# VectorE's patch-closing moves as maxima over an axis of length one, and two rows of transposes at other positions

**Trace summary.** The page is one execution under the profiler, slowest core; times in us unless marked ns, Lnnn a source line. Parts: engine busy times, 40 slices in busy tenths (PEclk is TensorE's granted clock), DMA queues, the critical chain, the costliest instruction groups (busy, mean ns, idle before and its releaser), DMA issues. The chain is left out here.

```text
span 3576.5 us, 94615 instructions
## 1 busy us (share of the span) xinstructions
PE 3116.6 (87%) x35984; PEld 2566.8 (72%) x35984; DVE 2487.3 (70%) x4274; ACT 1524.4 (43%) x2549; POOL 1766.4 (49%) x1051
## 2 busy tenths in 40 slices
PE   5999999999999999999947745888788878887888
PEld 4888888888888888888834434777677767676776
DVE  5777777777777777776667724666666676766666
ACT  2121121211212112121125635777777777777776
POOL 3566665556565565656630023445445534544543
PEclk9999999999999999999967766999899989999999
DMA  5002020120201102000058852333333433343332
GB/s 136 18 23 64 21 65 19 30 58 21 65 21 34 50 21 65 21 18 21 18 199 336 341 171 60 79 96 101 103 85 95 115 81 84 86 127 80 80 85 58
DMA packets 132095, 290.92 MB, mean 81 GB/s; under 512 B 28369, under 2 KB 64466, under 8 KB 130770
## 3 DMA queue, kind: packets, MB, share of 16 engines
q1 hardware_dynamic: 112338, 237.76, 23.4%
q10 hardware_dynamic: 18432, 33.56, 2.5%
q0 software_dynamic: 1152, 17.30, 1.1%
HBM read 202.82 MB, written 85.74 MB: 81 GB/s over the span
## 5 line engine op out<-in xcount | busy, mean ns | idle before, releaser
L469 DVE SCALAR_TENSOR_TENSOR prod<-filt,bf,xn 128x512 f32<-128x512 f32 x1024 | 760.8, 748 | 410.1 <-PE filt L531 402.2
L531 PE MATMUL filt<-x_hi,wf_lo 128*128 128x512 f32 x2304 | 907.3, 394 | 0.0
L531 PE MATMUL filt<-x_hi,wf_hi 128*128 128x512 f32 x2304 | 903.7, 392 | 4.1 <-POOL x_lo L227 4.1
L531 PE MATMUL filt<-x_lo,wf_hi 128*128 128x512 f32 x2304 | 901.9, 391 | 0.0
L293 ACT ACTIVATE fu_hi<-fused 128x512 fp32r<-128x512 f32 x128 | 81.0, 633 | 1211.5 <-DVE fused L409 1211.5
L1352 PE MATMUL tps<-ident,xnq 128*126 128x128 f32 x2816 | 413.4, 293 | 180.8 <-DVE xnq L1271 99.5
L1364 PE MATMUL aps<-r_hi,w2u 128*126 128x352 f32 x1536 | 455.5, 364 | 98.8 <-DVE r_lo L1276 60.6
L245 POOL TENSOR_TENSOR sums<-prod 128x1024 f32<-128x1024 f32 x128 | 308.2, 2408 | 470.0 <-DVE prod L469 470.0
L1218 ACT ACTIVATE cols<-aps,b2u,own 126x352 f32<-126x352 f32 x768 | 449.9, 663 | 164.9 <-DVE cols L1300 163.7
L1300 DVE TENSOR_SCALAR cols<-aps,own,b2u 126x352 f32<-126x352 f32 x768 | 442.2, 638 | 101.4 <-PE aps L1364 100.0
L531 PEld LDWEIGHTS filt<-x_lo,wf_hi 128*128 128x128 f32 x2304 | 433.2, 188 | 98.6
(11 more groups left out here) (139 smaller groups left out, 3743.5 us busy)
## 6 DMA issues: line engine op xcount, KB each, us to landing
xn<-x SPq DMA_DIRECT2D x32, 1024.0 KB, 12.2
y<-ybuf ACTq DMA_DIRECT2D x128, 256.0 KB, 2.0
ys<-y SPq DMA_DIRECT2D x32, 1024.0 KB, 9.6
xs<-x SPq DMA_DIRECT2D x32, 1024.0 KB, 15.6
r<-rb POOLq DMA_DIRECT2D x8, 2112.0 KB, 11.6
r_lo<-r SPq DMA_DIRECT2D x64, 264.0 KB, 5.1
out<-res SPq DMA_DIRECT2D x128, 120.0 KB
xq<-x SPq DMA_DIRECT2D x64, 168.0 KB, 3.1
```

Of the source, the lines that this page charges most:

```text
L469: dve.scalar_tensor_tensor(prod[:, t, k, :].rearrange("p (h w) -> p h w", w=W), filt[:, (t * K0 + k) % RING, :].rearrange("p (h w) -> p h ...
L531: last = pe.matmul(dst, w(t), v(t), start=(n == 0), stop=(n == len(terms) - 1))
```

**Starting point.**

| | before |
|---|---|
| time, median of 3 runs | 3583.85 us (3581.49 to 3586.32) |
| profiled execution | 3578.27 us, span 3576.5 us |
| granted TensorE clock, mean | 0.942 of full speed |
| PE busy | 3116.6 us (87%) |
| PE weight load busy | 2566.8 us (72%) |
| DVE busy | 2487.3 us (70%) |
| ACT busy | 1524.4 us (43%) |
| POOL busy | 1766.4 us (49%) |

**Task.**

```python
r = einsum('bchw,oc->bohw', x, w1) + b1          # 256 -> 128 channels
r = relu(batchnorm(r))
wm = einsum('bchw,oc->bohw', r, w2) + b2         # 16 groups x 49 taps for each pixel
wm = wm.reshape(b, G, 1, K * K, h, w)
xu = unfold(x, K).reshape(b, G, GC, K * K, h, w)
out = (wm * xu + eps).sum(axis=3)

x = x + L0(gn(x), ...)
x = x + L1(gn(x), ...)
```

**Change tried.** The closing move is written as a `tensor_reduce` with a maximum over an added innermost axis of length one, in place of a `tensor_copy`; the elements read and written are the same. TensorE's first two rows of transposes follow the taps of positions 16 and 23 instead of 18 and 21. VectorE's first two moves follow its columns 12 and 19 instead of 14 and 21, and ScalarE's copies of the first row follow its column 17 instead of 20.

```diff
         NEXT_NORM = 16
-        T_AT = (18, 21)
-        WRAP_AT = (14, 21)
-        COPY_AT = 20
+        T_AT = (16, 23)
+        WRAP_AT = (12, 19)
+        COPY_AT = 17
         PATCH_AT = (14, 15, 17, 19)
         AHEAD = 3
...
                     at = PC * BR * c
-                    dve.tensor_copy(xnq[64:P, :, at:at + K1], xnq[64:P, :, at + PATCH:at + PATCH + K1]).then_inc(wrapped, 1)
+                    end = xnq[64:P, :, at + PATCH:at + PATCH + K1].rearrange("p m (j o) -> p m j o", o=1)
+                    dve.tensor_reduce(xnq[64:P, :, at:at + K1], end, mybir.AxisListType.X, ALU.max).then_inc(wrapped, 1)
```

**Effect.** Faster: a run takes 3.5% less time than it did.

The changed kernel takes 3458.36 us (3455.18 to 3462.61) against 3583.98 us, each the median of four runs, a ratio of 0.965 with a 95% interval of 0.9634 to 0.9667: about 125.6 us less. The two profiled executions differ by 116 us (3578.27 and 3462.61 us), so sums over the traces account for 116.

What follows compares the result with a forecast made beforehand. The prediction took a chain of waits mostly through PE, with DVE's closing move on it, to bound the second part. 80 + 25 + 32 - 13, about 124 us less, gave 3458 us, 8 times in 10 between 3410 and 3520.

Steps and rivals of the forecast that it cites:

- The copy waits for GpSimd, the maximum does not: VectorE's closing move in the second part: the copy waits for GpSimd's SBUF access, a maximum over a length-one axis should not.
- the 0.2 to 0.3 us that were forecast: Estimated time of one closing move of 64x56 elements as a maximum, taken from the short copies.
- 80 us for the moves and 25 us for the transposes behind them: Second part: the chain keeps about 25 of 108 us of moves, minus 80; transposes restored near 0.9 us a unit, minus 25.
- 32 us for the second row's move no longer in its way: First part, second row: its move comes four positions ahead, so stops of DVE and PE fall away, about 1 us a unit.
- Plus 13 us for the third row right behind the second: Third row right behind the second, its move and ScalarE's copies between: a cost of 0.4 us a unit, 13 us.

**Why the prediction was right in the time, and where its sum was wrong.**

**The main cause.** The kernel became 125.6 us faster (ratio 0.965, 0.9634 to 0.9667) because two waits of TensorE ahead of its transposes shrank: the wait for VectorE's closing moves from 99.5 to 3.1 us, and the wait for ScalarE's copies of the transposed rows from 79.4 to 45.1 us. The moves, as copies, had waited for GpSimd's operations (172.6 us for 352 copies of which each needs 0.19 us; as maxima they take 73.8 us). The copies of the first transposed row, which ScalarE made only behind its column 20, held the second row about as long as the move did. Either half alone brought less than half of the gain: the maximum at the old positions 59 us, the new positions with the copy 31 us, together 90 us. The other 36 us or so (each of the gains is uncertain by some 6 us) come only with both.

**The copy waits for GpSimd, the maximum does not: right.** The prediction read this from two long copies, one of which it saw end with a GpSimd operation. In the whole trace of the kernel before, 105 copies took over 0.3 us, and every one of them ended within 0.06 us of the end of a GpSimd operation. With the two operations by which GpSimd scales and adds the next unit's input cut to one row of each half, and nothing else changed, the copies fell from 172.6 to 106.6 us. As maxima in the changed kernel, all 352 took 207 to 217 ns, and 151 of them began and ended inside a GpSimd operation. The Trainium skill, SBUF — State Buffer, "Who interferes with whom", says that a copy in one of VectorE's two-port modes and a GpSimd operation take a shared pair of ports one after the other, and that `tensor_reduce` never does on this chip; both traces agree, by these numbers. The median of the maximum is 209 ns against 193 ns of the copy, inside the 0.2 to 0.3 us that were forecast. The Trainium skill, VectorE: DVE Perf Modes, "The perf-mode tier table", lists `tensor_reduce` in the plain mode only and an fp32 copy one mode faster; the 16 ns agree with it in sign.

**80 us for the moves and 25 us for the transposes behind them: too much for the maximum alone.** This step counted the moves' time on the chain as if nothing stood behind it. With the maximum alone TensorE's idle time that ended with a move fell from 99.5 to 8.7 us, as the step had it. The transposes took 10 us less, not 25: of the two rows that the prediction saw behind a long move, one had taken 1.97 us, but the other only 1.09 us. And the idle time that ended with ScalarE's copies, which the step put at nothing, rose from 79.4 to 117.5 us. The kernel gained 59 us, not 105. Ahead of the second row of transposes the gap shrank only from 57.7 to 46.4 us.

**32 us for the second row's move no longer in its way: one of two waits.** The prediction gave VectorE's move as what holds the second row. The move did hold it: of the 57.7 us ahead of that row, 36.7 us ended with a move. But ScalarE's copies of the first row came at nearly the same moment, and this step left them out. With the maximum in place, all of the 46.4 us that were left ended with them, and the move put from column 21 to column 19 brought nothing (ratio 0.9874, against 0.9836 without that edit). With ScalarE's copies put from column 20 to 18 besides, the kernel took 3467.92 us instead of 3534.38 us, 66 us less, and the gap ahead of the second row fell from 57.8 to 3.8 us. Against the maximum at the old positions the two edits together brought 52 us, so the earlier copies, whose new position the prediction did not mention, are a large part of the whole gain. That they would have done it with the move left at column 21 is not shown, as no run moved them alone. With the maximum at the old positions the move ended, at the median, 1.1 us into a gap of 1.5 us, so by estimate most of the gap would have stayed.

**Plus 13 us for the third row right behind the second: wrong in sign.** TensorE's gap ahead of the third row fell from 65.8 to 32.0 us. The prediction named the right wait, for ScalarE's copies, but counted it as new: in the kernel before 49.5 of the 65.8 us ended with them already. The gap of a unit fell from 1.98 to 1.03 us at the median, about the time of one row of transposes (0.87 to 1.14 us), which fits with the later second row filling part of that wait with work. What the new positions cost is elsewhere: ScalarE's columns come later behind its earlier copies, and TensorE now waits 24 us for them ahead of taps, where it had waited under 1 us (with the new positions and the copy it is the same 24 us):

```profile
PE aps L1365 <- ACT cols L1218: 24.0, 34, 0.8
```

This is a line of the waits of the kernel after: us in total, times, longest.

**The sum.** 80 + 25 for the moves and their clock, 32 and minus 13 for the positions made 124 us, and 125.6 us were measured. As single effects, 105 us were forecast for the maximum and 59 measured; 19 us for the positions and 31 measured. That the total fits to 2 us comes from the 36 us that only both together give, which the prediction did not have: the agreement is that close by luck.

**Where the 36 us come from.** Each unit has a first part, the taps with the first three rows of transposes, and a second part, the products with the other rows. In the first part the new positions save about the same with the copy (714.0 to 666.8 us over all units) as with the maximum (688.5 to 643.9 us). The difference lies in the second part. With the copy the new positions put 111 moves of over 0.3 us instead of 74 beside GpSimd's scaling and adding; the copies rose from 172.6 to 230.6 us, TensorE's idle time in the second part that ended with a move rose from 40.5 to 74.4 us, and this part grew from 666.7 to 688.2 us. With the maximum no move took over 0.22 us at either positions: that idle time is 2.8 us at the old positions and 2.7 us at the new ones, and the second part shrank from 634.7 to 620.5 us. The 34 us that the positions add to this wait with the copy, and not with the maximum, account for nearly all of the 36. TensorE's mean granted clock from 2237 us to the end was 0.95 of full speed before, 0.96 with either half alone and 0.97 with both. How much of the whole gain is the clock's was not separated.

What the remaining differences of position add to earlier copies of ScalarE's is small: with the maximum, rows behind 18 and 21, moves at 14 and 19 and copies at 18 the ratio is 0.969 (0.9667 to 0.9712), and 0.965 (0.9634 to 0.9667) with rows behind 16 and 23, moves at 12 and 19 and copies at 17. The intervals touch, so this part stays open.

**What to carry to other kernels.**

A short copy within SBUF on VectorE can take more than ten times its own time when GpSimd is at work on long operations (here up to 2.58 us against 0.19 us); look at the longest of a group beside its median, and at whether the long ones end with a GpSimd operation. Before the whole of such a wait is booked as gain, ask which wait stands next behind it: here 91 us of the wait for the moves went with the maximum alone, and the wait for ScalarE's copies, which ended at nearly the same moment, took 38 us of it back. Two edits whose waits end close together are to be judged together, since each alone shows little. And an edit that moves operations in time can put them beside another engine's work: the new positions lost 21 us in the second part of the units as long as the moves were copies.

**What the runs showed that had not been expected.**

Moving only VectorE's second move ahead, from column 21 to 19, gained nothing with the maximum, and the kernel came out a little slower (0.9874 against 0.9836, the intervals just touching). The move did not wait there: VectorE was idle for no more than 0.06 us ahead of it in any unit. It now stands ahead of two of VectorE's columns, and ScalarE's copies of the first row, which follow ScalarE's column 20, ended later: 1.81 us after TensorE's last tap instead of 1.44 us, at the median for the first of the two, so that the gap ahead of the second row grew from 46.4 to 57.8 us. That the 0.24 us by which the move sets the columns back explains the larger part of this is argued from the order of the program; no run separated it from the lower granted clock (0.94 against 0.96).

A maximum over an axis of length one costs 209 ns for 64x56 elements, 16 ns more than the copy, which is little against copies of up to 2581 ns.
